# A recurrent kernel whose input parts and gate columns are laid out in runs of time, with the 16-step input copy moved from POOL to VectorE

### Which function is being tuned?

```python
def lstm_scan(x, h0, Wx, Wh, b):
    xW = jnp.einsum('ntd,dg->ntg', x, Wx) + b
    Hdim = h0.shape[1]
    c0 = jnp.zeros_like(h0)
    def step(carry, xw_t):
        prev_h, prev_c = carry
        a = xw_t + prev_h @ Wh
        i = jax.nn.sigmoid(a[:, :Hdim])
        f = jax.nn.sigmoid(a[:, Hdim:2 * Hdim])
        o = jax.nn.sigmoid(a[:, 2 * Hdim:3 * Hdim])
        g = jnp.tanh(a[:, 3 * Hdim:])
        next_c = f * prev_c + i * g
        next_h = o * jnp.tanh(next_c)
        return ((next_h, next_c), next_h)
    _, hs = jax.lax.scan(step, (h0, c0), jnp.swapaxes(xW, 0, 1))
    return jnp.swapaxes(hs, 0, 1)

x = x + _L0_cond_ref(x, ...)          # first layer
x = x + lstm_scan(x, cond, Wx, Wh, b) # second layer
```

### What was edited?

The parts in `xw` now lie by gate, batch and time, with time innermost, and a gate's columns in PSUM are 16 floats apart, with the 16 steps of a half in a run. VectorE writes and reads the parts as 512 elements in a row. The recurrent matmuls write 4 columns 64 bytes apart and the sums read them so; the add of the inputs reads and writes runs of 32 columns. The copy of the next 16 steps' inputs leaves POOL; VectorE does it after the operations of step 3 of each half (`XS_STEP`), as 96 rows of 16 elements, and has one more counter to reset. `xw` loses its padding per part.

```diff
@@ -52,10 +52,12 @@
 NBLOCK = CHUNK // BLOCK
 XW_STEP = GATES * BATCH
 XW_PART = CHUNK * XW_STEP
-XW_PAD = HALF * XW_STEP
+XW_HALF = HALF * XW_STEP
+XW_ROWS = NK * 3 * XW_STEP
 NPART = 3
 N_VEC = NW * NK + NMG + BATCH * NK
 OUT_FIRST = 5 * 16
+XS_STEP = 3
 H_SCALE = 4096.0
 G_COLS = 2 * BATCH
 
@@ -98,7 +100,7 @@
         wx_sb = sb("wx_sb", [P, NK, GATES * D], F32)
         wh_parts = sb("wh_parts", [P, NK * NMG * 2 * P], F16)
 
-        work = sb("work", [P, NK * NPART * (XW_PART + XW_PAD) // 2], F32)
+        work = sb("work", [P, (XW_ROWS * CHUNK + HALF) // 2], F32)
         small8 = sb("small8", [P, 2048], F32)
         pair_a = sb("pair_a", [P, 2, TC], F32)
         pair_b = sb("pair_b", [P, 2, TC], F32)
@@ -133,14 +135,17 @@
 
 
         whp = wh_parts[:, :].rearrange("p (k n s j) -> p k n s j", k=NK, n=NMG, s=2)
-        xw = work[:, :].bitcast(BF16)[:, 0:NK * NPART * (XW_PART + XW_PAD)]\
-            .rearrange("p (m s c) -> p m s c", m=NK, s=NPART)
+        xw_flat = work[:, :].bitcast(BF16)
+        xw = xw_flat[:, 0:XW_ROWS * CHUNK].rearrange("p (m s g c) -> p m s g c", m=NK, s=NPART, g=GATES)
+        xw_first = xw_flat[:, 0:XW_ROWS * CHUNK].rearrange("p (m r t) -> p m r t", m=NK, t=CHUNK)[:, :, :, 0:HALF]
+        xw_later = xw_flat[:, HALF:HALF + XW_ROWS * CHUNK].rearrange("p (r t) -> p r t", t=CHUNK)
 
         h_half = pair_b[:, :, :].rearrange("p n t -> p (n t)")[:, 0:2 * NK * BATCH * HALF]\
             .rearrange("p (s k b t) -> p s k b t", s=2, k=NK, b=BATCH)
         hist = small8[:, :].rearrange("p (k b t) -> p k b t", k=NK, b=BATCH)
         h_parts = sb("h_parts", [P, 2, NK, G_COLS], F16)
-        xs = sb("xs", [P, NK, NPART, XW_PAD], BF16)
+        xs = sb("xs", [P, NK, NPART, GATES, BATCH * HALF], BF16)
+        xs_rows = xs[:, :, :, :, :].rearrange("p m s g (b t) -> p (m s g b) t", b=BATCH)
         pre = sb("pre", [P, NK, XW_STEP], F32)
 
         gc = sb("gc", [P, NK, (GATES + 1) * BATCH], F32)
@@ -203,6 +208,7 @@
         act_done = [sem(f"act_done{s}") for s in range(2)]
         dve_done = [sem(f"dve_done{s}") for s in range(2)]
         xs_added = [sem(f"xs_added{s}") for s in range(2)]
+        xs_next = [sem(f"xs_next{s}") for s in range(2)]
         pool_done = [sem(f"pool_done{s}") for s in range(2)]
 
 
@@ -292,10 +298,6 @@
                 pool.sem_inc(pool_passed, 1)
                 with pool.Fori(0, NBLOCK) as blk:
                     for s in range(2):
-
-                        pool.wait_ge(xs_added[s], 1)
-                        pool.tensor_copy(xs[:, :, :, :], xw[:, :, :, bass.ds(blk * (2 * XW_PAD) + (1 + s) * XW_PAD, XW_PAD)])\
-                            .then_inc(pool_done[s], 1)
 
                         wait_dve(pool, s * HALF + HALF - 1, *(("h", m) for m in range(NK)))
                         pool.tensor_copy(hist[:, :, :, bass.ds(blk * BLOCK + s * HALF, HALF)],
@@ -519,11 +521,12 @@
             dve.memset(h_parts[:, :, :, :], 0.0).then_inc(state_zero, 1)
             dve.memset(gc[:, :, :], 0.0).then_inc(state_zero, 1)
             dve.memset(hist[:, :, :, :], 0.0).then_inc(y_ready, 1)
-            dve.memset(xw[:, :, :, XW_PART:XW_PART + XW_PAD], 0.0).then_inc(scale_step, 1)
+            dve.memset(xw_flat[:, XW_ROWS * CHUNK:XW_ROWS * CHUNK + HALF], 0.0).then_inc(scale_step, 1)
             dve.memset(scrap[:, 0:1], 0.0).then_inc(pe_gates[1], HALF * len(CLASSES))
             dve.memset(scrap[:, 1:2], 0.0).then_inc(act_done[1], HALF * n_act)
             dve.memset(scrap[:, 2:3], 0.0).then_inc(xs_added[1], 1)
-            dve.memset(scrap[:, 3:4], 0.0).then_inc(pool_done[1], 2)
+            dve.memset(scrap[:, 3:4], 0.0).then_inc(pool_done[1], 1)
+            dve.memset(scrap[:, 5:6], 0.0).then_inc(xs_next[1], 1)
             dve.memset(scrap[:, 4:5], 0.0).then_inc(dve_done[1], HALF * n_dve)
 
             dve.wait_ge(h0_product, 1)
@@ -545,27 +548,25 @@
 
                     def part(i):
                         at = (CLASS_GATES[CELL] + CLASS_GATES[OUT]).index(g)
-                        return xw[:, m, i, 0:XW_PART].rearrange("p (t g b) -> p g b t", g=GATES, b=BATCH)[:, at]
-
-                    def bt(ap):
-                        return ap.rearrange("p (b t) -> p b t", b=BATCH)
+                        return xw[:, m, i, at, :]
 
                     dve.wait_ge(xw_full, c * NMG + (n + 1))
 
-                    dve.tensor_tensor(bt(full)[:, :, 0], bt(full)[:, :, 0], h0_gates[:, g, m, :], ALU.add)\
+                    dve.tensor_tensor(full[:, 0::CHUNK], full[:, 0::CHUNK], h0_gates[:, g, m, :], ALU.add)\
                         .then_inc(xw_step, 1)
                     dve.wait_ge(xw_step, steps + 1)
-                    dve.tensor_copy(part(0), bt(full)).then_inc(xw_step, 1)
+                    dve.tensor_copy(part(0), full).then_inc(xw_step, 1)
                     dve.wait_ge(xw_step, steps + 2)
-                    dve.tensor_tensor(bt(rest), bt(full), part(0), ALU.subtract).then_inc(xw_step, 1)
+                    dve.tensor_tensor(rest, full, part(0), ALU.subtract).then_inc(xw_step, 1)
                     dve.wait_ge(xw_step, steps + 3)
-                    dve.tensor_copy(part(1), bt(rest)).then_inc(xw_step, 1)
+                    dve.tensor_copy(part(1), rest).then_inc(xw_step, 1)
                     dve.wait_ge(xw_step, steps + 4)
-                    dve.tensor_tensor(part(2), bt(rest), part(1), ALU.subtract).then_inc(xw_ready, 1)
+                    dve.tensor_tensor(part(2), rest, part(1), ALU.subtract).then_inc(xw_ready, 1)
                     if g == GATES - 1:
 
                         dve.wait_ge(xw_ready, c * NMG + (n + 1))
-                        dve.tensor_copy(xs[:, m, :, :], xw[:, m, :, 0:XW_PAD]).then_inc(xs_first, 1)
+                        dve.tensor_copy(xs[:, m].rearrange("p s g (b t) -> p (s g b) t", b=BATCH), xw_first[:, m])\
+                            .then_inc(xs_first, 1)
                 dve.memset(h0_gates[:, :, :, :], 0.0).then_inc(scale_step, 1)
 
                 with dve.Fori(0, NBLOCK) as blk:
@@ -579,7 +580,7 @@
                                 wait_gates(dve, t, m, cls)
                                 ins = dve.tensor_reduce(
                                     into.rearrange("p (g b) -> p g b", b=BATCH),
-                                    ps[:, cls, m, i * CLASS_COLS[cls]:(i + 1) * CLASS_COLS[cls]]
+                                    ps[:, cls, m, i:i + (CLASS_COLS[cls] - 1) * HALF + 1:HALF]
                                     .rearrange("p (g q b) -> p g b q", q=2, b=BATCH), axis=AX.X, op=ALU.add)
                             elif what == "mul":
                                 wait_act(dve, t, ("sig", m), ("cand", m))
@@ -604,15 +605,21 @@
 
 
                             o = 1 - s
-                            dve.wait_ge(pool_done[o], 2)
+                            dve.wait_ge(pool_done[o], 1)
                             wait_act(dve, t, ("sig", 0))
                             dve.memset(scrap[:, 8:9], 0.0).then_inc(pe_gates[o], -HALF * len(CLASSES))
                             dve.memset(scrap[:, 9:10], 0.0).then_inc(act_done[o], -HALF * n_act)
                             dve.memset(scrap[:, 10:11], 0.0).then_inc(xs_added[o], -1)
-                            dve.memset(scrap[:, 11:12], 0.0).then_inc(pool_done[o], -2)
+                            dve.memset(scrap[:, 11:12], 0.0).then_inc(pool_done[o], -1)
+                            dve.memset(scrap[:, 13:14], 0.0).then_inc(xs_next[o], -1)
                             dve.memset(scrap[:, 12:13], 0.0).then_inc(dve_done[o], -HALF * n_dve)
-
-                dve.wait_ge(pool_done[1], 2)
+                        if i == XS_STEP:
+
+                            dve.wait_ge(xs_added[s], 1)
+                            dve.tensor_copy(xs_rows, xw_later[:, :, bass.ds(blk * BLOCK + s * HALF, HALF)])\
+                                .then_inc(xs_next[s], 1)
+
+                dve.wait_ge(pool_done[1], 1)
                 for k in range(NK):
                     ins = dve.tensor_tensor(hist[:, k], hist[:, k], xT[:, k, :, bass.ds(c * CHUNK, CHUNK)], ALU.add)
                 ins.then_inc(y_ready, 1)
@@ -681,11 +688,9 @@
 
             def add_inputs(m, cls):
 
-                into = ps[:, cls, m, 0:HALF * CLASS_COLS[cls]]\
-                    .rearrange("p (t g q b) -> p t g q b", t=HALF, q=2, b=BATCH)[:, :, :, 0, :]
+                into = ps[:, cls, m, 0:HALF * CLASS_COLS[cls]].rearrange("p (g q c) -> p g q c", q=2, c=BATCH * HALF)[:, :, 0]
                 for i in range(NPART):
-                    src = xs[:, m, i, :].rearrange("p (t g b) -> p t g b", g=GATES, b=BATCH)
-                    src = src[:, :, 0:3, :] if cls == CELL else src[:, :, 3:4, :]
+                    src = xs[:, m, i, 0:3] if cls == CELL else xs[:, m, i, 3:4]
                     ins = pe.matmul(into, identb[:, :], src, start=(i == 0), stop=True, skip_group_check=True)
                 return ins
 
@@ -737,16 +742,16 @@
                                 waited = newest
```

(6 more changed lines are left out.)

### What does the profiler show before the change?

The page is one execution under the profiler, slowest core; times in us unless marked ns, Lnnn a source line. Parts: engine busy times, 40 slices in busy tenths (PEclk is TensorE's granted clock), DMA queues, the critical chain, the costliest instruction groups (busy, mean ns, idle before and its releaser), DMA issues.

```text
span 9184.2 us, 630194 instructions
## 1 busy us (share of the span) xinstructions
PE 8281.3 (90%) x267457; PEld 7748.5 (84%) x267457; DVE 7147.4 (78%) x58986; ACT 4788.6 (52%) x33058; POOL 290.5 (3%) x278
## 2 busy tenths in 40 slices
PE   8779999799979999799997999889997999979999
PEld 4369998799969999699996999779996999969999
DVE  7987777877787777877778777777778777787777
ACT  1135554455535555355553555445553555535555
POOL 1100000000000000000000000000000000000000
PEclk9865555555565555655556555655556555565555
DMA  1000000000000000000000000000000000000000
GB/s 69 11 10 6 6 5 5 9 6 6 6 8 5 6 6 6 8 6 6 6 6 8 5 6 6 4 9 6 6 6 8 6 6 6 6 8 5 6 6 10
DMA packets 14763, 72.29 MB, mean 8 GB/s; under 512 B 804, under 2 KB 840, under 8 KB 10568
## 3 DMA queue, kind: packets, MB, share of 16 engines
q1 hardware_dynamic: 11520, 28.31, 0.8%
q10 hardware_dynamic: 72, 0.02, 0.0%
HBM read 19.94 MB, written 8.39 MB: 3 GB/s over the span
## 4 chain that ended last, share of the span: by engine, by line
PE 78%; DVE 15%; issue 6%; ACT 1%; DMA 0%; POOL 0%; DVEq 0%; SPq 0%; POOLq 0%; ACTq 0%
PE ps L749 74%; DVE h_parts L600 2%; PE ps L689 2%; DVE work L558 2%; DVE work L562 2%; DVE pair_b L560 2%; PE ps L662 1%; DVE pre L580 1%; DVE work L564 1%; DVE pair_a L468 1%; DVE gc L589 1%; DVE uv L586 1%; PE ps L714 0%; DVE pair_a L555 0%; DVE pair_b L596 0%
## 5 line engine op out<-in xcount | busy, mean ns | idle before, releaser
L749 PE MATMUL ps<-h_parts,wh_parts 128*128 128x4 f16 x262144 | 7356.4, 167 | 187.0 <-DVE h_parts L600 117.0
L749 PEld LDWEIGHTS ps<-h_parts,wh_parts 128*128 128x128 f16 x262144 | 7310.1, 104 | 227.6 <-DVE h_parts L600 127.6
L580 DVE TENSOR_REDUCE pre<-ps 128x6 f32<-128x12 f32 (+1 forms) x16384 | 2623.2, 162 | 1573.4 <-PE ps L749 1237.4
L373 ACT ACTIVATE gc<-pre 128x2 f32<-128x2 f32 x8192 | 1632.2, 199 | 3072.6 <-DVE pre L580 2992.2
L381 ACT ACTIVATE gc<-pre 128x2 f32<-128x2 f32 x8192 | 1605.9, 196 | 206.4 <-DVE pre L580 156.6
L385 ACT ACTIVATE tanh_c<-gc 128x2 f32<-128x2 f32 x8192 | 1630.1, 199 | 0.0
L600 DVE SCALAR_TENSOR_TENSOR h_parts<-pair_b,h_parts 128x2 f16<-128x2 f32 x8192 | 1440.4, 176 | 212.4
L377 ACT ACTIVATE gc<-pre 128x4 f32<-128x4 f32 x8192 | 1582.5, 193 | 26.3
L586 DVE TENSOR_TENSOR uv<-gc 128x4 f32<-128x4 f32 x8192 | 1294.7, 158 | 92.1
L596 DVE TENSOR_TENSOR pair_b<-gc,tanh_c 128x2 f32<-128x2 f32 x8192 | 1318.3, 161 | 0.0
L589 DVE TENSOR_TENSOR gc<-uv 128x2 f32<-128x2 f32 x8192 | 1299.2, 159 | 0.0
(11 more groups left out here) (85 smaller groups left out, 1240.2 us busy)
## 6 DMA issues: line engine op xcount, KB each, us to landing
work<-in_x_dram SPq DMA_DIRECT2D x8, 1024.0 KB, 5.2
out_dram<-rows SPq DMA_DIRECT2D x32, 256.0 KB, 2.2
wx_sb<-in_L_cond_Wh_dram SPq DMA_DIRECT2D x1, 4096.0 KB, 15.0
wx_sb<-in_L_cond_Wx_dram SPq DMA_DIRECT2D x4, 1024.0 KB, 5.5
wh_parts<-in_L_cond_W_f_dram SPq DMA_DIRECT2D x1, 1024.0 KB, 5.5
wh_parts<-in_L_cond_W_i_dram SPq DMA_DIRECT2D x1, 1024.0 KB, 7.8
wh_parts<-in_L_cond_W_h_dram SPq DMA_DIRECT2D x1, 1024.0 KB, 10.0
pair_a<-in_L_cond_b_f_dram ACTq DMA_DIRECT2D x1, 2.0 KB
```

The lines of the kernel that those rows point to most:

```text
L373: act.activation(gc[:, m, 6:8], pre[:, m, 4:6], ACT.Tanh, scale=unscale)\
L580: ins = dve.tensor_reduce(into.rearrange("p (g b) -> p g b", b=BATCH), ps[:, cls, m, i * CLASS_COLS[cls]:(i + 1) * CLASS_COLS[cls]] .rearr ...
L749: ins = pe.matmul(ps[:, cls, m, col:col + G_COLS], whp[:, k, g * NK + m, part, :], h_parts[:, t % 2, k, :], start=False, stop=(at == LAST[ ...
```

### What were the times without the change?

| what | value |
|---|---|
| median of 3 runs | 9244.57 us (9235.23 to 9246.69) |
| span of the profiled execution | 9184.2 us |
| PE (TensorE matmul) busy | 8281.3 us (90%), 267457 instructions |
| DVE (VectorE) busy | 7147.4 us (78%), 58986 instructions |
| ACT (ScalarE) busy | 4788.6 us (52%), 33058 instructions |
| POOL busy | 290.5 us (3%), 278 instructions |
| chain that ended last | PE 78%, DVE 15%, issue 6%, ACT 1% |

### What happened to the run time?

The kernel now needs 5.2% less time.

The changed kernel took 8769.44 us (8750.74 to 8774.28, 4 runs) beside 9245.63 us for the kernel before (9235.23 to 9248.07, 4 runs): a ratio of 0.9482, 95% interval 0.9471 to 0.9494, faster by 476 us. The forecast was 8975 us, between 8880 and 9080. The side was right, and the gain was forecast too small.

What follows compares the result with a forecast made beforehand. VectorE was taken to bound the input stage and TensorE the recurrence, with VectorE close behind. A gain of 385 us against 113 us of costs gave about -270 us: 8975 us, between 8880 and 9080.

Steps and rivals of the forecast that it cites:

- The main cause: Input stage: contiguous parts cut VectorE's unit to 2.9 us, under TensorE's 3.43; stage from 114 to 66 us, 385 us gained.
- The clock held: TensorE in the input stage: clock expected to stay at 1.00, after 3 us for the first products at low clock.
- POOL's copy was off the path: Recurrence: POOL's 1.5 us copy of the next inputs was taken as off the path, so no gain was counted.
- a loss of 113 us: Recurrence: 109 us for the copy moved to VectorE plus 4 us for one more memset.
- The moved copy: VectorE in the recurrence: 1.2 us per copy, 0.4 us fitting a gap, some 0.85 us delaying, 128 times: 109 us.
- Free columns: PSUM accesses 64 bytes apart taken as free; strongest rival: 2 ns more per recurrent matmul, 524 us; chance of slower 0.07.

### Why the forecast had the side right and the size wrong

**The main cause was forecast.** In the input stage VectorE split every 512 sums into three bf16 parts, written 8 elements apart, and TensorE waited for it. With the parts in runs of time a unit's five operations took 2.4 us where they had taken 6.5. TensorE's products, 3.43 us per unit, became the bound: a stage went from 114 to 65.5 us (66 forecast), 386 us in 8 stages (385 forecast), of 476 us measured. With the layout alone, the copy left on POOL, the kernel took 8940.2 us beside 9332.3 us, a ratio of 0.9576.

**The clock held, as forecast.** With the products in one row for 57 us the granted clock was 0.50 for the first few and then 1.00 (2.4 GHz) to the end. At 0.50 (1.2 GHz) products start 0.855 us apart in the trace of before, so had the clock stayed there a unit would have taken 8 x 0.855 = 6.8 us, more than VectorE took before. The first products at the low clock cost 57.5 - 55 = 2.5 us, against 3 forecast.

**"POOL's copy was off the path" was the step that failed.** The forecast gave the recurrence a loss of 113 us; it gained 90 by the timed runs (50 in the two traces). No one waited for the result of POOL's copy, but while it ran, one VectorE instruction with two SBUF inputs was held until it ended: 1.28 us for a usual 0.16, and TensorE idled 0.92 us behind it, in each of 128 halves. The step in which the copy ended took 4.51 us before and 3.50 us after the change, 129 us over the execution. With the move alone, layouts untouched, the kernel was faster by 82 us (9250.2 beside 9332.3, ratio 0.9905), where my reasons gave a loss. The sign could be read beforehand: the mean of L600, the operation that makes the low part of h, was 176 ns where its like took 154 to 161, and 117 us of TensorE's idle time named L600.

**The moved copy was mis-sized.** I scaled a short copy of 353 ns for 384 elements to 1.2 us for 1536 elements; it took 560 ns. By the Trainium skill, VectorE: DVE Perf Modes, Walkthrough: the 8-slice pipeline in each mode, a 16-bit copy within SBUF can move up to 4 elements in a cycle of 0.96 GHz, which gives an estimate of 400 ns without the fixed part; the measured 560 ns lies above that and far under my 1.2 us. Then I charged 0.85 us of delay per half, 109 us in all. Measured, the first matmul that needs a result made after the copy starts 44 ns behind the matmul before it, against 30 ns in a kernel that leaves the copy out: some 2 us in all. With the copy left out the ratio was 0.9508, beside 0.9482 and 0.9467 with it on other occasions, so no cost showed in the times either.

**What I had no term for: a wait that grows when others go.** Some steps hold TensorE for 0.3 to 0.4 us at the 74th or 98th of their 128 matmuls, where it waits for no semaphore, and the waits end about 1.4 us after a 16.4 KB instruction packet lands. On one chip, the layout alone had 310 us of them, and the changed kernel without any copy 432 us: the held steps gave 137 us, these waits took 122 us of it back, short gaps elsewhere gave 38, and 53 us were left. Between the kernels before and after it is the same: the held steps gave 129 us, these waits grew by 124, short gaps elsewhere gave some 45, and 50 us were left in the traces. That the instructions' arrival is the cause rests on this timing and on the place, which shifts with the count of instructions; no run changed the supply itself. Why the short gaps shrank stays open. How much of these waits belongs to the chip is open too, as the kernel before was traced on one occasion only.

**Free columns, as forecast, and something more.** Recurrent matmuls that write 4 columns 64 bytes apart came 27 ns apart, and sums took 167 and 156 ns, as before (168 and 155). The order of PSUM matters for the adds of the inputs: with the columns by step and the inputs by time they took 346 or 396 ns instead of 264, and the kernel with 346 took 8845 us where the changed one took 8732.

### What carries over to other kernels?

Price an engine's side work by what it holds as well as by who waits for its result: look in the timeline for single instructions of the neighbour that are several times their median, and for whether they end with the other engine's. Where a stage is set by an operation with short strides, the gain of a contiguous layout ends at the next engine's time, so count that engine first, at the clock it will then have. And where TensorE runs short matmuls almost without a pause, part of a wait that is removed may come back elsewhere: here 122 of 137 us did, as what looks like waits on its instruction stream.

### What did the runs show that I had not expected?

- A POOL copy of 1.49 us held one VectorE instruction with two SBUF inputs each time, for up to 1.28 us (1.45 us in the kernel with the new layout and the copy on POOL), until 6 to 15 ns after its own end, and sums that read PSUM never took over 0.17 us.
- TensorE never passed a certain place in its program, which comes once in a step, sooner than 1.12 us after a 16.4 KB instruction packet had landed, in 1920 steps of each of eight profiles.
- Converting 512 f32 to bf16 took 1308 ns when written 8 elements apart and 426 ns when contiguous; the subtraction with a bf16 input and a bf16 output fell from 2450 to 693 ns.
- An add of 96 bf16 columns through the identity took 263 to 267 ns with both sides in the same order, 346 ns when read 16 elements apart, and 396 ns when written every 12th float. A matmul of 4 columns showed nothing of this, at one each 27 ns.
- The same kernel took 9227, 9246 and 9332 us (the kernel before, on three occasions, two of them on chips known to differ), so only ratios taken on one occasion compare.
